# Expert routing moved into the front block, and attention's weighted sums with the values as weights

### Which function is being tuned?

```python
# layer 0: experts take the tokens with the best affinity (capacity 2), x is the residual
aff = softmax(layernorm(x) @ gate_w.T)      # over 8 experts, per token
...
# layer 1: per head of 8 values
energy = einsum('nqhd,nkhd->nhqk', q, k)    # then mask, / sqrt(128)
attention = softmax(energy, axis=3)
out = einsum('nhql,nlhd->nqhd', attention, v)
out = out.reshape(N, q_len, 128) @ fc_weight.T
```

### What does the change do?

1. The layer norm, the transposes, the logits and the softmax of the first router move from the head of the experts' block to the end of the front block, as tasks of each half in the scheduled order (c_stats to c_aff). The warmers there now run up to the logits of the second half. The weight folding and the decay constants become scheduled tasks too. The table load for silu stands at the end of the front.
2. The front's offsets are new, and two input loads change places between the queues (x of half 1, and the keys of half 0); the scaling of bq stands after the first norm.
3. In the experts' block the selection matrix and the gather (sel, xe) go by halves into four banks, 10 warmers stand for 6 in front of the key's transpose, and 5 warmers (TAIL_WARMERS) are put after the block's last matmul.
4. In attention a unit's four matmuls hold the values as weights (128 x 18) and move the 128 columns of transposed probabilities, each into its own block of 32 partitions of one bank. A copy (turn_copy, ScalarE for even and VectorE for odd units) and one 128 x 128 transpose (turn) for the four bring the rows back. The bank of a unit is free for new scores only after turn_copy.
5. The back's offsets are new.

```diff
+EARLIER_FRONT = ({"a_probT_copy": 95, "a_q": 48, "decay": 26, "ln": 113, "lninv0": -52, "root": 44}, {"a2": -122, "ix": -161})
     # front_order, per half
     add("add", u, "DVE", 0.42, ("zT", u))
+    add("c_stats", u, "DVE", 0.74, ("add", u))
+    add("c_rstd", u, "ACT", 0.6, ("c_stats", u))
+    add("c_norm", u, "DVE", 0.55, ("c_rstd", u))
+    add("c_x", u, "PE", 0.4, ("c_norm", u))
+    add("c_xT", u, "ACT", COPY, ("c_x", u))
+    add("c_logits", u, "PE", 0.55, ("c_xT", u))
+    add("c_top", u, "DVE", 0.4, ("c_logits", u))
+    add("c_raise", u, "ACT", 0.22, ("c_top", u))
+    add("c_aff", u, "DVE", 0.6, ("c_raise", u))
...
     # experts' block, TensorE
-    for u in range(HALVES):  # transposes of xn, then logits of all four tiles
...
+    pe.wait_ge(const, 3)
+    nc.tensor.transpose(bank_x[0][:, 0:P], chip.aff[:], chip.ident[:]).then_inc(affT_ps, 1)
...
-    for _ in range(6):
+    for _ in range(10):
         keep_warm(nc, chip, bank_y[1])
     pe.wait_ge(key_ready, 1)
...
+    for u in range(HALVES):
+        pe.wait_ge(sel_ready, u + 1)
+        for t in tiles_of(u):
+            at = (t - TPH * u) * SLOTS
+            for g in range(2):
+                half = slice(S * g, S * g + S)
+                last = nc.tensor.matmul(sent[u][g][:, at:at + SLOTS], chip.xn[half, t, :],
+                                        sel[half, t * E0:(t + 1) * E0, :].rearrange("p e c -> p (e c)"),
+                                        start=True, stop=True)
...
     last.then_inc(out_ps, 1)
+    for _ in range(TAIL_WARMERS):
+        keep_warm(nc, chip, bank_y[1])
...
     # back, attention, TensorE
-    for i in range(UP):
-        cols = (b % 2) * PAIRS * 2 * VW + (UP * g + i) * 2 * VW
-        h0 = 2 * (UP * g + i)
-        last = nc.tensor.matmul(bank_o[:, cols:cols + 2 * VW], probT[:, k % 2, i * P:(i + 1) * P],
-                                chip.v[:, b, h0:h0 + 2, :].rearrange("p h f -> p (h f)"), start=True, stop=True)
+    for i in range(UP):
+        h0 = 2 * (UP * g + i)
+        last = nc.tensor.matmul(bank_e[k % 4][32 * i:32 * i + 2 * VW, 0:P],
+                                chip.v[:, b, h0:h0 + 2, :].rearrange("p h f -> p (h f)"),
+                                probT[:, k % 2, i * P:(i + 1) * P], start=True, stop=True)
     last.then_inc(o_ps, 1)
+elif what == "turn":
...
+    nc.tensor.transpose(bank_o[:, at:at + P], turn[:, k % 2, :], chip.ident[:]).then_inc(turn_ps, 1)
...
+elif what == "turn_copy" and k % 2 == 0:     # ScalarE; odd units on VectorE
+    act.wait_ge(o_ps, k + 1)
+    if k >= 2:
+        act.wait_ge(turn_ps, k - 1)
+    nc.scalar.activation(turn[:, 0, :], bank_e[k % 4][:, 0:P], ACT.Identity).then_inc(turn_sa, 1)
```

More of the change, by code:

```diff
@@ L286, in front_order @@
     add("zeros", 0, "POOL", 2.6)
-    for u, (x, c) in enumerate(((3.9, 5.6), (4.3, 6.6))):
+    for u, (x, c) in enumerate(((4.0, 5.6), (4.8, 6.8))):
         add("x_at", u, f"x{u}", x)
@@ L383, in stage_front @@
         share = sb("share", [P, HALVES, TPH])
+        c_top = sb("c_top", [P, HALVES, TPH])
+        shifted = sb("shifted", [P, HALVES, TPH, E0])
+        raised = sb("raised", [P, HALVES, TPH, E0])
+        c_total = sb("c_total", [P, HALVES, TPH])
+        c_share = sb("c_share", [P, HALVES, TPH])
         hT = sb("hT", [P, N])
@@ L423, in stage_front @@
              "rs_s", "z", "tap", "in_ps", "zT_ps"))
+        cT_ps, cT_sb, logits, shifted_ready, raised_ready = (
+            per_half(n) for n in ("cT_ps", "cT_sb", "logits", "shifted_s", "raised_s"))
         chip.sems.give_back(1)
@@ L497, in _ @@
                     last.then_inc(o_ps[u], 1)
+                elif what == "c_x":
+                    pe.wait_ge(xn_ready["c_"][u], 1)
+                    for t in range(TPH):
+                        last = nc.tensor.transpose(bank_xq[u][:, t * P:(t + 1) * P], chip.xn[:, TPH * u + t, :], chip.ident[:])
+                    last.then_inc(cT_ps[u], 1)
+                elif what == "c_logits":
+                    pe.wait_ge(cT_sb[u], 1)
+                    for t in range(TPH):
+                        last = nc.tensor.matmul(logits_of(u)[:, t, :], hT[:, u * HALF + t * P:u * HALF + (t + 1) * P],
+                                                chip.weight("router0"), start=True, stop=True)
+                    last.then_inc(logits[u], 1)
                 elif what == "in":
@@ L673, in _ @@
                     row_scaled(chip, chip.xn, chip.x, chip.mv, chip.rstd, u, xn_ready[st][u])
+                    if what == "a_norm" and u == 0:
+                        dve.wait_ge(chip.w_in[0], 16)
+                        nc.vector.tensor_scalar(bq[:], chip.weight("bq"), SCALE, None, ALU.mult).then_inc(bq_ready, 1)
+                elif what == "c_top":
+                    dve.wait_ge(logits[u], 1)
+                    steps.done(nc.vector.tensor_reduce(c_top[:, u], logits_of(u), AX_X, ALU.max))
+                    nc.vector.tensor_tensor(shifted[:, u], logits_of(u), along(c_top[:, u]), ALU.subtract).then_inc(shifted_ready[u], 1)
+                elif what == "c_aff":
+                    dve.wait_ge(raised_ready[u], 1)
+                    steps.done(nc.vector.tensor_reduce(c_total[:, u], raised[:, u], AX_X, ALU.add))
+                    steps.done(nc.vector.reciprocal(c_share[:, u], c_total[:, u]))
+                    nc.vector.tensor_tensor(aff[:, TPH * u:TPH * u + TPH, :], raised[:, u], along(c_share[:, u]), ALU.mult)
                 elif what == "prep":
@@ L753, in _ @@
                     rows = chip.x[:, TPH * u:TPH * u + TPH, :]
-                    nc.vector.tensor_tensor(rows, bank_c[u].rearrange("p (t d) -> p t d", d=D), rows, ALU.add)
+                    steps.done(nc.vector.tensor_tensor(rows, bank_c[u].rearrange("p (t d) -> p t d", d=D), rows, ALU.add))
+TAIL_WARMERS = 5
 def stage_experts0(chip):
@@ L822, in stage_experts0, with slots_of, moved @@
         block = ctx.enter_context(nc.Block())
[L824 to L829, removed]
+        def slots_of(g, u):
+            return xe[:].rearrange("p e (t g) c -> p e t g c", g=2)[:, :, TPH * u:TPH * u + TPH, g, :].rearrange("p e t c -> p t e c")
+        def moved(g, u):
+            return sent[u][g][:, 0:TPH * SLOTS].rearrange("p (t e c) -> p t e c", t=TPH, e=E0)
         @block.tensor
         def _(pe):
[L833 to L848, removed]
+            pe.wait_ge(const, 3)
+            nc.tensor.transpose(bank_x[0][:, 0:P], chip.aff[:], chip.ident[:]).then_inc(affT_ps, 1)
             pe.wait_ge(rn_ready, 1)
             pe.wait_ge(chip.bias_in, 16 * (TPH + 1 + len(BIAS_ROWS)))
-            nc.tensor.matmul(bank_g[1][:, 0:E1], rn_b[:], chip.weight("router1"), start=True, stop=False)
-            nc.tensor.matmul(bank_g[1][:, 0:E1], chip.ones[:], chip.rb_row[:], start=False, stop=True).then_inc(rb_ps, 1)
-            for _ in range(6):
+            nc.tensor.matmul(bank_y[0][:, 0:E1], rn_b[:], chip.weight("router1"), start=True, stop=False)
+            nc.tensor.matmul(bank_y[0][:, 0:E1], chip.ones[:], chip.rb_row[:], start=False, stop=True).then_inc(rb_ps, 1)
+            for _ in range(10):
                 keep_warm(nc, chip, bank_y[1])
@@ L860, in _ @@
                 keep_warm(nc, chip, bank_y[1])
[L861 to L869, removed]
+            for u in range(HALVES):
[7 more added lines that the diff above has]
+                                                start=True, stop=True)
+                        if t == TPH * u + TPH - 1:
+                            last.then_inc(xe_ps[g], 1)
             pe.wait_ge(chip.ffn0_in, 16 * 3)
-            pe.wait_ge(xe_sa, 1)
-            pe.wait_ge(xe_sd, 1)
+            pe.wait_ge(xe_sa, 2)
+            pe.wait_ge(xe_sd, 2)
             def answer(e):
                 pe.wait_ge(h_ready, e + 1)
+                if e == 0:
+                    pe.wait_ge(prep_sb, 1)
                 if e >= 2:
@@ L1000, in _ @@
             steps = Steps(dve, dve_steps)
-            scores = bank_l[:, 0:TE].rearrange("p (t e) -> p t e", e=E0)
-            along = lambda ap: ap.unsqueeze(2).broadcast_to([P, TILES, E0])
             def largest(rnd, src, left):
@@ L1014, in largest @@
                 steps.done(last)
-            norm_both(chip, dve, steps, mv_ready, rstd_ready, xn_ready)
             nc.vector.tensor_scalar(chip.rw[:], chip.weight("router1"), chip.weight("rn_g"), None, ALU.mult)
             nc.vector.tensor_scalar(rn_b[:], chip.ones[:], chip.weight("rn_b"), None, ALU.mult).then_inc(rn_ready, 1)
-            dve.wait_ge(logits, 1)
-            steps.done(nc.vector.tensor_reduce(top[:], scores, AX_X, ALU.max))
-            nc.vector.tensor_tensor(shifted[:], scores, along(top[:]), ALU.subtract).then_inc(shifted_ready, 1)
-            dve.wait_ge(raised_ready, 1)
-            steps.done(nc.vector.tensor_reduce(total[:], raised[:], AX_X, ALU.add))
-            steps.done(nc.vector.reciprocal(share[:], total[:]))
-            nc.vector.tensor_tensor(aff, raised[:], along(share[:]), ALU.mult).then_inc(aff_ready, 1)
```

(14 more changed lines are left out.)

157 lines of the change are left out of this document (74 added, 83 removed).

### Where does the old version spend its time?

One profiled execution on the slowest core, in us unless ns is written; L12 is line 12 of the kernel. 1 busy time (PEld: TensorE's weight loads), 2 busy tenths in 40 slices (PEclk: granted clock), 3 DMA queues, 4 the chain that ended last, 5 costly groups with the idle time before them and its releaser, 6 DMA issues.

```text
span 228.5 us, 4096 instructions; the slowest of 8 cores (226.4 to 228.5 us)
## 1 busy us (share of the span) xinstructions
PE 205.3 (90%) x1473; PEld 160.1 (70%) x1473; DVE 132.5 (58%) x413; ACT 123.2 (54%) x340; POOL 34.7 (15%) x78
## 2 busy tenths in 40 slices
PE   5599979798759899997999999999999999999992
PEld 2154535345326399984798989786899999999992
DVE  1338877856674637227647487957794752636311
ACT  2362774947655133325798468930774367554650
POOL 4030000000010398000019521002300010000000
PEclk9999999999985799999999999999999999999999
DMA  5999999910000000000000000000000000000000
GB/s 84 296 313 338 338 333 330 321 80 3 0 0 0 1 3 1 0 3 1 0 3 0 3 0 3 0 3 0 3 0 3 0 0 3 24 0 3 0 0 26
DMA packets 2924, 14.40 MB, mean 63 GB/s; under 512 B 325, under 2 KB 1621, under 8 KB 2136
## 3 DMA queue, kind: packets, MB, share of 16 engines
q1 hardware_dynamic: 2488, 13.87, 18.9%
q10 hardware_dynamic: 416, 0.26, 0.6%
HBM read 13.87 MB, written 0.26 MB: 62 GB/s over the span
## 4 chain that ended last, share of the span: by engine, by line
PE 44%; ACT 6%; DVE 2%; issue 1%; DVEq 0%; ACTq 0%
PE d_bk L1496 13%; PE d_bk L1375 5%; PE d_bk L268 4%; PE d_bk L1481 4%; PE d_bk L1433 3%; PE d_bk L1483 3%; PE d_bk L1482 3%; ACT d_prob L1533 2%; PE d_bk L1362 2%; PE d_bk L1353 2%; ACT d_h L1591 1%; ACT c_qd L1525 1%; PE d_bk L1446 1%; PE d_bk L1411 1%; PE d_bk L1347 1%
## 5 line engine op out<-in xcount | busy, mean ns | idle before, releaser
L268 PE MATMUL a_bk<-c_ident_b 128*128 128x512 bf16 x137 | 34.9, 393 | 2.4 <-POOL c_ident_b L629 2.4
L1591 ACT ACTIVATE d_h<-d_bk,c_w 128x256 f32<-128x256 f32 x64 | 25.1, 476 | 17.2 <-PE d_bk L1483 17.2
L1496 PE MATMUL d_bk<-c_w,d_h 128*128 128x128 f32 x256 | 30.1, 275 | 0.0
L1496 PEld LDWEIGHTS d_bk<-c_w,d_h 128*128 128x128 f32 x256 | 29.6, 192 | 0.2
L268 PEld LDWEIGHTS a_bk<-c_ident_b 128*128 128x128 bf16 x137 | 13.6, 101 | 16.7 <-POOL c_ident_b L629 2.4
L1481 PE MATMUL d_bk<-d_fT_hi,c_w_hi 128*128 128x256 f32 x64 | 19.4, 304 | 0.9 <-ACT d_h L1591 0.9
L1533 ACT ACTIVATE d_prob<-d_bk,d_negtop 128x128 f32<-128x128 f32 x64 | 17.9, 383 | 4.0 <-DVE d_negtop L1658 4.0
L1483 PE MATMUL d_bk<-d_fT_hi,d_w_lo 128*128 128x256 f32 x64 | 18.0, 281 | 0.0
L1482 PE MATMUL d_bk<-d_fT_lo,c_w_hi 128*128 128x256 f32 x64 | 17.9, 280 | 0.0
L268 PE MATMUL d_bk<-c_ident_b 128*128 128x512 bf16 x60 | 16.6, 379 | 0.8 <-PEq L766 0.8
L1375 PEld LDWEIGHTS d_bk<-c_v,d_probT 128*128 128x128 f32 x128 | 15.8, 191 | 1.0 <-DVE d_probT L1664 0.4
(11 more groups left out here) (292 smaller groups left out, 411.3 us busy)
## 6 DMA issues: line engine op xcount, KB each, us to landing
c_w<-ffn_w SPq DMA_DIRECT2D x2, 2048.0 KB, 19.5
c_gate<-ffn_gate SPq DMA_DIRECT2D x1, 2048.0 KB, 27.9
c_up<-ffn_up SPq DMA_DIRECT2D x1, 2048.0 KB, 33.9
c_down<-ffn_down SPq DMA_DIRECT2D x1, 2048.0 KB, 39.3
c_w<-pack SPq DMA_DIRECT2D x1, 1223.0 KB, 11.2
c_w<-pack SPq DMA_DIRECT2D x1, 594.0 KB, 10.4
c_ctx_t<-ctxT SPq DMA_DIRECT2D x2, 256.0 KB, 7.0
c_ctx_n<-ctx SPq DMA_DIRECT2D x1, 512.0 KB, 8.5
```

Of the source, the lines that this page charges most:

```text
L268: nc.tensor.matmul(bank[:].rearrange("p (i k) -> p i k", k=P), eye, eye.unsqueeze(1).broadcast_to([P, 4, P]), start=True, stop=True)
L1496: last = nc.tensor.matmul(bank_y[i % 2][:, t * D:(t + 1) * D], h[:, i % 2, m, t * P:(t + 1) * P], chip.w2[:, e * M + m, :], start=(m == 0) ...
L1591: nc.scalar.activation(h[:, i % 2, m, :], pair(bank_h[m // 2])[:, m % 2, :], ACT.Gelu, bias=chip.weight("b1")[:, e * M + m:e * M + m + 1]) ...
```

### How fast was the old version?

| what | us |
|---|---|
| median of 3 runs | 232.42 |
| the profiled execution's own time | 230.35 |
| its span on the slowest core (core 7) | 228.5 |
| spans of the 8 cores | 226.4 to 228.5 |

### What happened to the run time?

The kernel now needs 0.84% less time.

The changed kernel takes 230.71 us (median of 20 runs, 228.82 to 232.65) where the kernel before takes 232.65 us beside it (230.8 to 235.8). The ratio is 0.9916, with a 95% interval of 0.9888 to 0.9944: faster by 0.8%, 2 us, where 5 us were forecast. The profiled execution took 230.82 us; its slowest core, core 1, has a span of 229.1 us, and the eight cores 226.1 to 229.1 us.

The account below looks back on a forecast made before the run. TensorE was taken to bound the attention stretch. Routing, with tail warmers' cost counted, was to give 2 us less, attention 3 us less and the new orders zero: 227.5 us predicted, range 223.5 to 232.0.

Parts of the forecast that it names:

- Moving the router into the front: Routing: half 0's norm, transposes and logits run while half 1 ends its last layer; 1.9 us less before selection and gather.
- warmers in the gaps keep the 2.4 GHz level: Routing moved into the front: warmers keep TensorE's clock up, part of 0.5 us less for transposes and smaller waits.
- The selection and the gather by halves: Experts' block, routing: selection matrix and gather done by halves should give another 0.5 us.
- Attention, the size of TensorE's saving: Four overlapping blocks, 0.25 to 0.3 us, plus a 0.12 us transpose: 0.4 us less in each of 16 units, 6.4 us.
- Attention, what reaches the end: About half of attention's 6.4 us of saved TensorE work should reach the kernel's end: 3 us less.
- the freed slots are partly filled by warmers: Attention: one of the reasons given why only about half of TensorE's saving reaches the end; no size of its own.
- Tail warmers: End of the experts' block: five warmers in front of a barrier may cost 0.4 us.
- The orders: New task orders of front and back: could not be priced, given zero.
- The way to the other side: Attention: column blocks run serially, about 0.85 us; 3 to 4 us more, 234 us; slower by over 1% had chance 0.09.

### Why the forecast of 5 us was wrong

The changed kernel is 0.8% faster, ratio 0.9916 [0.9888, 0.9944], 2 us. What makes it faster on a typical core is the new order of the front block's tasks: the front's last residual add comes 2.1 us earlier than before (61.3 against 63.4 us). With the old offsets put back it came at 65.0 us, and the kernel was slower than before, 1.009 [1.0028, 1.0152]. The two parts that the forecast lived on did little. The router's move cost 1.3 us where 2.4 were to be won, and attention won 0.5 us, with 0.5 more behind it, where 3 were forecast. What took the rest is a wait and warmers (dummy matmuls) that came with the change.

- **Moving the router into the front: forecast 2.4 us less, measured 1.3 us more** (14.5 to 15.8 us from the front's last add to the first expert matmul; 15.4 to 16.0 in other traces of the same code). The norm, the logits and the softmax themselves saved what was forecast: from the last add to the last affinity 5.3 us in place of 7.1, 1.8 of the 1.9 us. The failing step was to subtract them and to keep all that stood behind them in place. The transpose of the affinities, which came 0.1 us behind them, now comes 2.6 us behind. The table load for silu holds the barrier 0.7 us past the last affinity (read from the trace; no run moved it). Then the transpose waits 1.6 us for memsets of GpSimd, which begins about 1 us after the others; without that wait the stretch was 14.4 us. And TensorE, idle for 3.9 us, ran ten warmers at 0.43 us each on the 1.2 GHz level, 0.5 to 1.4 us past the moment when the key was ready. With the wait, four warmers and the five tail warmers taken out together, the stretch was 13.2 us: 2.6 us less than in the changed kernel, 1.3 less than before the change. What is still short of 2.4 is for the most part the 1.0 us that stays between the last affinity and its transpose, for the table load and the barrier. The step "warmers in the gaps keep the 2.4 GHz level" held inside the front (the last four records of logits took 0.60 us there, 0.15 each, against 0.23 before), and failed across the barrier, where there are none.
- **The selection and the gather by halves: forecast 0.5 us less.** From the key's transpose to the first expert matmul took 2.8 us in place of 3.6, but part of that is the clock, back earlier behind ten warmers: with six warmers it was 3.2 to 3.6 us.
- **Attention, the size of TensorE's saving: forecast 6.4 us, measured 5.6.** That four matmuls in column blocks of one bank overlap was right: 0.34 us for a unit in place of 0.80 to 1.0 (forecast 0.25 to 0.3). The transpose was somewhat larger than its 0.12 us: 0.26 where the next unit's blocks follow at once, 0.17 in the mean. Together 0.52 us a unit in place of 0.87.
- **Attention, what reaches the end: forecast half, 3 us; measured 0.5 us up to the back's first expert matmul and 0.5 behind it.** This is the step of attention that failed. The forecast named the reason as an aside, "the freed slots are partly filled by warmers", and didn't price it: warmers took 4.9 of the 5.6 us. The order is fixed, so a warmer in a slot that isn't free holds up what follows. Without the 39 warmers inside attention the stretch was 51.7 us in place of 53.9, and the kernel 0.9823 [0.9738, 0.9909] of before. The same edit on the kernel before, which has 17 there, took the stretch from 54.4 to only 54.2 us where the clock stayed up. That the warmers cost 2.2 us is shown; why their slots weren't free is not. The plan counts 0.46 us for weighted sum and transpose of a unit where the trace has 0.52 (before, 0.92 against 0.87), which points that way, but no run changes a length.
- **Tail warmers: forecast 0.4 us more, measured 0.7** (2.8 to 3.5 us from the experts' last add to the back's first transpose). Without them the step was 3.1 us: the 0.4 us are theirs, and the other 0.3 us is not explained.
- **The orders: forecast zero, measured 2.1 us less in the front** and 0.5 behind attention. A list of offsets can't be priced from rows, but this one decided the sign. The measured 230.7 us lies within the forecast range, 223.5 to 232.0 us, by luck: a gain that was priced at zero covers a loss where a gain was forecast.
- **The way to the other side,** column blocks one after another, did not happen.
- **The clock in the experts' block** (0.81 for 4 to 15 us, which costs 0.7 to 2.0 us) can't be charged to the change or cleared from it. In the traces it comes by die (cores 0 to 3, cores 4 to 7). The trace of the result has it, and so have both traces of the changed code on one chip, one of them a second time in the back. The same code had 1.00 in the traces from two other chips. On the first of these chips the kernel before also had a lower mean clock (0.969 against 0.976 elsewhere), but no trace of it was taken there.

By the slowest core attention looks otherwise. With the old back put behind the new front, the typical core lost 0.9 us, but the kernel came to 1.0044 [1.0003, 1.0086] of before in place of 0.9916, some 3 us (two ratios from different calls): the very 3 us of the forecast, but by luck, since the trace has one core whose clock fell to 0.50 for 6 us. Over all traces this befell 2 of 24 cores with the old attention and its warmers, 5 of 8 without them, and 0 of 56 with the new one, its warmers in or out. That the new attention guards the clock is what these counts suggest; no run isolates why.

### What carries over to other kernels?

When work ahead of a wait is moved away, walk the path again from what is left: memsets, table loads and warmers that cost nothing in its shadow are now the path. Here one wait and four warmers too many took 2.6 us, more than the 2.4 us that the move was to win. A dummy matmul in a fixed order is free only where its slot is; after any change to TensorE's work, take them out once and see if the time falls, and look at the granted clock of all cores when you do. When a change brings new offsets for the order, run it with the old order as well before crediting anything else. When engine work was freed and the end didn't move, add up what fills the engine now.

### What did the runs show of the hardware?

- Column blocks: eight records 128 x 128 with 18 columns of weights each, in four blocks of 32 partitions, took 0.34 us. Going from them to whole-array work costs time: the first whole-array matmul starts 0.21 us behind the start of the last block's record, where two transposes of the same shape follow each other in 0.11 us; the profile's row of weight loads shows 0.21 us idle there, and 0.17 us on the way into the blocks. The Trainium skill, TensorEngine Tiling (Array Packing), Key Properties, says that changing the tiling mode drains TensorE; the trace agrees, with those 0.21 us.
- The clock: in the changed kernel's routing, core 7 was idle for 3.9 us, its window from 67.0 to 73.5 us has a granted clock of 0.50, the 1.2 GHz level, and from 74 us on it is at 2.4 GHz, behind ten warmers. With the old attention one core fell to 0.50 for 6 us right behind a window in which it was busy for 6.00 of 6.00 us. The Trainium skill, TensorE: Matmul & The Clock Gate, What's actually happening, has the throttled state as the default, which activity lifts. The routing stretch agrees, with those 6.5 us at 0.50; the fall in the old attention, behind a fully busy window, goes against it, and there the measurement stands.
- Besides these two levels the traces have a granted clock of 0.81, in three of eleven, with TensorE busy throughout and its records 0.133 us apart in place of 0.112. The four cores of a die had it for the same time within 0.6 us: 15.2 us on one die, 4.1 to 7.1 us on the other.
- GpSimd's first instruction after the barrier came at 67.77 us, 0.95 us after ScalarE's at 66.82, and 0.95 us after it on all 64 cores traced with the changed front.
- The slowest core of a trace is the one whose first scores start last in 7 of 11 traces, and in an eighth within 0.1 us of it. In the changed kernel's they start between 10.4 and 13.5 us, and the latest core ends last. In two of the other three traces the slowest is a core whose clock was at 0.50 for longer than on the others.
